# Sixteen weight tensors for one, router logits from unnormalised rows, another order of a step, and a subtraction moved from VectorE to GpSimd, in a graph layer followed by a mixture of experts

## The chip, the cores and the metric

The kernel runs on one core of a Trainium2 chip. A core has a matrix engine (TensorE, in the rows PE for matmuls and PEld for its weight loads), VectorE (DVE), ScalarE (ACT), GpSimd (POOL) and SyncE (SP), each with its own stream of instructions, and DMA queues. The streams are tied together by semaphores that the kernel writes out by hand. The metric is the device time of one execution in microseconds (us).

## The reference, cut to what matters

64 graphs of 128 nodes with 128 features pass a message-passing layer, written here as the kernel takes it, with a layernorm ahead and a residual behind it; then every node is a token of a mixture of 8 expert FFNs, of which it uses the best two.

```
u = layernorm(x)                            # per node, eps 1e-5
h = u @ W_msg;  msg = (A^T h) / deg         # A: 128x128 adjacency of the graph, deg = column sums
x2 = relu(u @ W_upd + msg + bias) + x
xt = layernorm(x2)
logits = xt @ Wr + br                       # 8 experts; softmax, the best two, their weights renormalised
xn = (xt - mean(xt)) * rsqrt(var(xt) + eps)
y_e = gelu((xn * g_e + b_e) @ W1_e + b1_e) @ W2_e + b2_e       # 128 -> 512 -> 128
out = x2 + sum over the two experts of weight_e * y_e
```

## The kernel before

**Two stages.** Stage A runs the graph layer and the routing and writes every token, with its two destinations, into a table `rows` in DRAM that has a segment for each expert. Stage B reads the segments in tiles of 128 rows, two tiles to a pair and 69 pairs in all, and runs the FFN of the tile's expert. Stage B starts when the last rows of stage A have landed and the tile tables are made.

**Stage A** goes in 8 groups of 8 graphs. Each engine has a function `step(j)` and calls it for j = -3 to 11; the pipeline over groups stands in the group numbers that the parts of a step take. Two groups make a batch, for which routing and places in the segments are worked out. In words, the parts that the change touches:

- ScalarE: copies the transposed normalised x from PSUM (`XNT`, L566) and the products x@[W_upd|W_msg] (`UH`, L548) of group j+1; normalises x2 of group j-1 again (`XT`, L558); writes its fp16 high half into the token rows `SR` (L575); turns the integer adjacency into floats (`AF`, L582); normalises x of group j+2 (`XN`, L587); copies the transposed XT from PSUM (`XTT`, L593); takes the root of the variances of group j, and of x of group j+3 (`root`, L615). In four steps it also writes the high halves of the FFN weights (L601, L603).
- VectorE: makes 1/root of the step before (`inverse_roots`, L1031 to L1048), the residual x2 (L1065, L1071) and statistics of group j, statistics of x of group j+3, the places of one batch (L1082 to L1115) and the routing of another (L1121 to L1165), and the fp16 low half of group j-1 in `SR` (`low_of_tokens`, L1078: XT minus high half). In the first steps it scales the expert weights for the layernorm's gain (`w1_factors`).
- TensorE: ranks of a batch, then for group j+1 the transposes of XN (L680), the products (L692 to L694) and the messages (L701); then for group j-1 the transposes of XT (L713) and the logits (L723). In steps -1 and 0 it also multiplies W1 by the layernorm factors (`w1_products`, L669).
- GpSimd: token numbers into `SR`; `back` (two products of 128x8 numbers, L479 and L483, that undo a scale for the logits); the scatter of group j-4, 64 tokens' worth of columns in 8 indirect DMA writes per group (L465), which waits for the places of its batch; and one power per batch (L498).

`XT` has one buffer: group n is written there only when the low half of group n-1 has been made from it.

**Stage B** has a loop of 8 pairs (one turn) on each engine: 7 turns as a hardware loop after 8 pairs written out, then 3 pairs and a few conditional ones. On TensorE a pair is 4 transposes, 24 matmuls of `up` (two tiles k, four quarters c of the hidden dimension, three products of fp16 halves each; L807 to L809) and 26 of `down` for the pair two before it (L820 to L825). The expert of a tile is known only at run time, so each weight address is worked out in registers of TensorE: `load_experts` loads four expert numbers (L771), `w2_places` and `w1_places` make one address per use (`lower_ap`). These stand in the middle of `up` and of `down`, between k=0 and k=1, and once more at the start of each turn (`first_of`). ScalarE (L626, L632), VectorE (L1288, L1296) and GpSimd (L506, L514) follow with gelu, halves, sums and indirect writes.

All fp16 weights lie in one tensor, `weights[128, 4, 4, 8, 128]` (part, quarter, expert, column). Before the weights are made, its memory holds the factors of `w1_products`, as fp32.

## Time and profile before

| | |
|---|---|
| time, median of 3 runs | 555.24 us (553.37 to 556.55) |
| the profiled execution: time | 553.77 us |
| the profiled execution: span of the trace | 551.8 us |
| stage A, up to the end of the last scatter | 0 to 236.2 us |
| tile tables | 236.2 to 243.6 us |
| stage B | 243.6 to 552 us |
| busy share of the span: PE, DVE, ACT, POOL | 69%, 54%, 49%, 41% |
| TensorE's granted clock over the span | 0.869 of full |

The span is that of the trace, about 2 us shorter than the time of the same execution. A busy share is an average over two stages that have nothing in common, so it is read by stage only.

### The profile page before, as it was taken

Reading aid. Unit: us, or ns where it says so; the run is one execution under the profiler, and the core shown is the slowest. Engines: PE = TensorE matmul, PEld = TensorE weight load, DVE = VectorE, ACT = ScalarE, POOL = GpSimd, SP = SyncE. Lnnn points to the kernel's source line nnn. Section 1 sums busy time; section 2 is a strip of 40 time slices with the busy share of each in tenths; the row PEclk is TensorE's granted clock in tenths of the full one; section 3 lists DMA queues with packets and bytes.
Section 4 is the critical chain, followed back from the end, with each engine's and each line's share of the span. In section 5 each row is a group of like instructions: output and inputs, shape, how many; then the busy total and the mean of one; then the engine's idle time right before and its main releaser. Section 6 shows DMA issues by size and latency. Waiting matters only on the chain.

```text
span 551.8 us, 13932 instructions
## 1 busy us (share of the span) xinstructions
PE 379.4 (69%) x4396; PEld 318.2 (58%) x4397; DVE 298.4 (54%) x928; ACT 268.8 (49%) x377; POOL 226.8 (41%) x260
## 2 busy tenths in 40 slices
PE   1899596697685410037778787787877878788852
PEld 1544375575574310036677676776767767677742
DVE  5437885875789714405544445544455445545532
ACT  4346755866875400016545365454554645455540
POOL 4000000227638776702445354453444444534434
PEclk9989967876885555559999899998999989999998
DMA  9912211202102162243444344343333323323201
GB/s 235 351 35 78 73 43 47 79 30 79 50 29 100 49 215 96 100 120 109 137 129 125 109 127 137 113 134 108 116 86 94 97 83 99 105 84 98 64 29 27
DMA packets 50069, 55.43 MB, mean 100 GB/s; under 512 B 6579, under 2 KB 42837, under 8 KB 50032
## 3 DMA queue, kind: packets, MB, share of 16 engines
q1 hardware_dynamic: 39760, 32.33, 21.0%
q0 software_dynamic: 8608, 21.51, 10.9%
q10 hardware_dynamic: 1664, 1.13, 0.7%
q8 instruction: 19, 0.31, 0.3%
q14 instruction: 18, 0.15, 0.1%
HBM read 31.42 MB, written 24.60 MB: 102 GB/s over the span
## 4 chain that ended last, share of the span: by engine, by line
PE 48%; issue 21%; POOL 15%; DVE 7%; ACT 6%; DMA 2%; SPq 1%; POOLq 0%; DVEq 0%; ACTq 0%
POOL rows L465 12%; PE zz L807 8%; PE zz L809 6%; PE zz L808 6%; PE msg L823 5%; PE msg L824 5%; PE msg L825 5%; PE zz L692 2%; PE msg L820 2%; POOL rt L498 2%; ACT XN L587 2%; PE bank L781 2%; DMA X<-in_x 1%; PE msg L781 1%; DVE UH L1065 1%
## 5 line engine op out<-in xcount | busy, mean ns | idle before, releaser
L626 ACT ACTIVATE zz<-zz,sc 128x1024 f32<-128x1024 f32 x69 | 75.1, 1088 | 193.1 <-PE zz L809 193.1
L807 PE MATMUL zz<-XN,weights 128*128 128x128 f16 x552 | 102.5, 223 | 51.4 <-issue 44.8
L1296 DVE SCALAR_TENSOR_TENSOR SR<-msg,SR 128x128 f32<-128x128 f32 x138 | 42.1, 346 | 129.7 <-PE msg L825 129.6
L506 POOL DMA_INDIRECT rows<-SR x70 | 68.9, 985 | 98.3 <-DVE SR L1296 87.5
L808 PE MATMUL zz<-XN,weights 128*128 128x128 f16 x552 | 102.0, 222 | 0.0
L809 PE MATMUL zz<-XN,weights 128*128 128x128 f16 x552 | 102.0, 222 | 0.0
L823 PE MATMUL msg<-weights,w1f 128*128 x552 | 101.9, 222 | 0.0
L824 PE MATMUL msg<-weights,w1f 128*128 x552 | 101.8, 222 | 0.0
L825 PE MATMUL msg<-weights,ADJ 128*128 x552 | 101.6, 222 | 0.0
L514 POOL DMA_INDIRECT out_rows<-SR x68 | 66.8, 982 | 77.5 <-DVE SR L1296 66.5
L1288 DVE SCALAR_TENSOR_TENSOR ADJ<-zz,sc,w1f 128x1024 f16<-128x1024 f32 x69 | 88.0, 1276 | 12.0 <-ACT w1f L632 12.0
L807 PEld LDWEIGHTS zz<-XN,weights 128*128 x552 | 54.7, 99 | 64.0 <-issue 57.1
L465 POOL DMA_INDIRECT rows<-SR,pos x64 | 68.0, 1063 | 41.2 <-DVE pos L1115 23.1
L632 ACT ACTIVATE w1f<-zz,sc 128x1024 f16<-128x1024 f32 x69 | 76.8, 1113 | 3.9
L823 PEld LDWEIGHTS msg<-weights,w1f 128*128 128x128 f16 x552 | 55.0, 100 | 0.0
L809 PEld LDWEIGHTS zz<-XN,weights 128*128 x552 | 55.0, 100 | 0.0
L824 PEld LDWEIGHTS msg<-weights,w1f 128*128 128x128 f16 x552 | 55.0, 100 | 0.0
L808 PEld LDWEIGHTS zz<-XN,weights 128*128 x552 | 54.9, 100 | 0.0
L825 PEld LDWEIGHTS msg<-weights,ADJ 128*128 128x128 f16 x552 | 54.9, 99 | 0.0
L692 PE MATMUL zz<-wgnn,XNT 128*128 128x256 f32 x128 | 46.3, 495 | 3.9 <-DVE bias L921 1.9
L723 PE MATMUL zz<-wr,XTT 128*128 128x8 f32 x128 | 26.5, 345 | 24.9 <-ACT XTT L593 22.3
L723 PEld LDWEIGHTS zz<-wr,XTT 128*128 128x128 f32 x128 | 25.8, 308 | 27.1 <-ACT XTT L593 19.0
(207 smaller groups left out, 598.0 us busy)
## 6 DMA issues: line engine op xcount, KB each, us to landing
SR<-rows SPq DMA_DIRECT2D x138, 132.0 KB, 2.1
X<-in_x SPq DMA_DIRECT2D x8, 512.0 KB, 4.2
ADJ<-in_adj SPq DMA_DIRECT2D x8, 512.0 KB, 3.9
w1f<-in_L_ffn_W SPq DMA_DIRECT2D x1, 2048.0 KB, 11.4
rows<-SR POOLq DMA_INDIRECT x70, 2.5
out_rows<-SR POOLq DMA_INDIRECT x68, 2.3
rows<-padrow SPq DMA_DIRECT2D x8, 132.0 KB, 3.2
rows<-SR,pos POOLq DMA_INDIRECT x64, 2.4
```

Of the source, the lines that this page charges most:

```text
L465: pool.indirect_dma_start(rows[:, :], bass.IndirectOffsetOnAxis(ap=pos[:, b % 2, k:k + 1], axis=0), SR[:, n % SLOTS_SR, g, :], None).then_ ...
L506: pool.indirect_dma_start(rows[:, :], bass.IndirectOffsetOnAxis(ap=R[:, q, POSB:POSB + 1].bitcast(I32), axis=0), R[:, q, :], None, bounds_ ...
L514: pool.indirect_dma_start(out[:, :], bass.IndirectOffsetOnAxis(ap=R[:, q, TOK:TOK + 1].bitcast(I32), axis=0), R[:, q, RES:RES + D], None, ...
L626: nc.scalar.activation(zz[u % 2][:], zz[u % 2][:], ACT.Gelu, scale=sc[:, 2:3]).then_inc(g_ready, 1)
L632: nc.scalar.activation(hh[:, u % DEEP], zz[u % 2][:], ACT.Copy, scale=sc[:, 5:6]).then_inc(hh_ready, 1)
L807: mm(z, wh, xt[:, u % DEEP, 2 * k], start=True, stop=False)
L808: mm(z, wh, xt[:, u % DEEP, 2 * k + 1], start=False, stop=False)
L809: last = mm(z, w1l[c][:, bass.ds(ex[k], 1), :], xt[:, u % DEEP, 2 * k], start=False, stop=True)
L823: mm(y, hh[:, u % DEEP, at_c], w2h[c][:, bass.ds(ex[k], 1), :], start=False, stop=False)
L824: mm(y, hh[:, u % DEEP, at_c], w2l[c][:, bass.ds(ex[k], 1), :], start=False, stop=False)
L825: last = mm(y, hl[:, u % DEEP, at_c], w2h[c][:, bass.ds(ex[k], 1), :], start=False, stop=(c == C - 1))
L1288: stt(hl[:, u % DEEP], zz[u % 2][:], sc[:, 5:6], hh[:, u % DEEP], ALU.mult, ALU.subtract)\
```

## The change

1. Each of the 16 blocks (part, quarter) of `weights` becomes a tensor of its own, `w1h0` to `w2l3`, [128, 8, 128]. The layernorm factors lie in two of them in halves.
2. The logits are made from transposed x2 itself, not from its normalised form: the router's weights are multiplied by a centring matrix once (`centre`, one matmul in the set-up), and `route` multiplies by the scale that is left. `back` on GpSimd goes.
3. The parts of a step stand in another order on TensorE, ScalarE and VectorE: the root of group j is taken right after `UH` and `XT`, the transposes and logits are those of group j and not of j-1, VectorE takes statistics of x of group j+4 and not of j+3, places and routing of a batch come one step sooner, and the residual goes by halves. Stage A has one more step at the start (j = -4).
4. `low_of_tokens` goes from VectorE to GpSimd, behind the scatter of the step; the power of a batch comes one step sooner.

```diff
-        weights = sb("weights", [P, 4, C, E, P], F16)
-        w1h, w1l, w2h, w2l = ([weights[:, k, c] for c in range(C)] for k in range(4))
+        w1h, w1l, w2h, w2l = ([sb(f"{name}{c}", [P, E, P], F16) for c in range(C)]
+                              for name in ("w1h", "w1l", "w2h", "w2l"))
         small_rows = sb("small_rows", [2 * E, P], F32)
-        small_cols = sb("small_cols", [P, 2 * E], F32)
+        small_cols = sb("small_cols", [P, 3 * E], F32)
...
-        mmat = weights[:, 0].rearrange("p c e n -> p (c e n)").bitcast(F32)[:, 0:E * P]\
-            .rearrange("p (e n) -> p e n", e=E)
-        last_of = weights[0:E, 1].rearrange("p c e n -> p (c e n)").bitcast(F32)[:, 0:E * P]\
-            .rearrange("p (e n) -> p e n", e=E)
+        def as_factors(w):
+            return w[:].rearrange("p e n -> p (e n)").bitcast(F32).rearrange("p (e n) -> p e n", e=HE)
+
+        mmat = [as_factors(w1h[k]) for k in range(2)]
+        last_of = [as_factors(w1l[k])[0:E] for k in range(2)]
+        centre = as_factors(w2l[0])[:, 0]
         b2sc = XNT[0:2].rearrange("p h n -> p (h n)").rearrange("p (e n) -> p e n", e=E)
         b2hi32 = UH[0:2].rearrange("p g d -> p (g d)")[:, 0:E * D].rearrange("p (e n) -> p e n", e=E)
...
             def scatter(n):
                 b = n // PAIR
                 pool.wait_ge(pos_ready, b + 1)
+                pool.wait_ge(xlow_ready, n + 1)
...
+            def low_of_tokens(n):
+                pool.wait_ge(xhigh_ready, n + 1)
+                high, low = (half[:, :, 0:P - 1] for half in halves(SR[:, n % SLOTS_SR]))
+                pool.tensor_tensor(low, XT[:, :, 0:P - 1], high, ALU.subtract).then_inc(xlow_ready, 1)
...
-            def back(n):
-
-                pool.wait_ge(r2_ready, 2 * (n + 1))
...
-                pool.tensor_tensor(vr2[:], ve[:, n % 2, 1], r3[:, n % 2, 1], ALU.mult).then_inc(back_ready, 1)
...
-                pool.tensor_tensor(back2[:, n % 4], vr2[:], r3[:, n % 2, 0], ALU.mult).then_inc(back_ready, 1)
...
-                if group(j - 1):
-                    back(j - 1)
...
                 if group(j - 4):
                     scatter(j - 4)
-                b = batch(j, 3)
+                if group(j - 1):
+                    low_of_tokens(j - 1)
+                b = batch(j, 2)
                 if b is not None:
                     pool.wait_ge(gap_ready, b + 1)
...
-                    act.wait_ge(x2_ready, 2 * m)
+                    act.wait_ge(x2_ready, 2 * m - 1 + k // 2)
...
-                        act.wait_ge(xt_done, 2 * n)
...
+                if group(j):
+                    roots(j)
+                    turned_rows(j)
...
-                if group(j - 1):
-                    for h in range(2):
-                        act.wait_ge(xt_done, 2 * (j - 1) + h + 1)
-                        nc.scalar.activation(XTT[:, h], bank[h], ACT.Copy).then_inc(xtt_ready, 1)
...
+                if j < 0 and has_roots(j):
+                    roots(j)
...
-                if 4 <= j < 4 + C:
-                    c = j - 4
+                if 5 <= j < 5 + C:
+                    c = j - 5
...
-                if has_roots(j):
...
+
+            def turn_normalized(m):
                 if m >= 1:
                     pe.wait_ge(uh_ready, 4 * m)
-                if m >= 3:
-                    pe.wait_ge(xtt_ready, 2 * (m - 2))
+                if m >= 2:
+                    pe.wait_ge(xtt_ready, 2 * (m - 1))
...
+            def turn_rows(n):
+                for h in range(2):
+                    pe.wait_ge(x2_ready, 2 * n + h + 1)
+
+                    pe.wait_ge(uh_ready, 4 * (n + 1) + h + 2 if group(n + 1) else 4 * STEPS)
+                    for g in range(HG):
+                        last = nc.tensor.transpose(bank[h][:, g * P:(g + 1) * P],
+                                                   SR[:, n % SLOTS_SR, h * HG + g, RES:RES + D], ident[:])
+                    last.then_inc(xt_done, 1)
+
             def logits(n):
-                for h in range(2):
-                    pe.wait_ge(xt_ready, G * n + HG * (h + 1))
-                    if h == 0:
-                        pe.wait_ge(uh_ready, 4 * min(n + 3, STEPS))
-                        if n >= 1:
-                            pe.wait_ge(xtt_ready, 2 * n)
-                    for g in range(HG):
-                        last = nc.tensor.transpose(bank[h][:, g * P:(g + 1) * P], XT[:, h * HG + g, :], ident[:])
-                    last.then_inc(xt_done, 1)
...
-                        last = mm(bank[LG][:, gg * E:(gg + 1) * E], XTT[:, h, g * P:(g + 1) * P], wr[:],
+                        last = mm(bank[LG][:, gg * E:(gg + 1) * E], XTT[:, h, g * P:(g + 1) * P], small_cols[:, 2 * E:],
...
-                b = batch(j, 4)
+                if group(j + 1):
+                    turn_normalized(j + 1)
+                b = batch(j, 3)
                 if b is not None:
                     ranks(b)
                 if b == BATCHES - 1:
                     totals()
+                if group(j + 1):
+                    products(j + 1)
+                if group(j):
+                    turn_rows(j)
                 if group(j + 1):
                     messages(j + 1)
                 if j == -2:
                     small_columns()
                 if -1 <= j <= 0:
                     w1_products(range((j + 1) * 4, (j + 2) * 4))
-                if group(j - 1):
-                    logits(j - 1)
+                if group(j):
+                    logits(j)
 
             stage_a(step)
 
...
+                v.wait_ge(setup_pe, 2)
+                nc.vector.tensor_copy(small_cols[:], bank[7][:, 0:3 * E]).then_inc(cols_ready, 1)
...
-                stt(w1l[c], w1f[:, :, c * P:(c + 1) * P], sc[:, 3:4], w1h[c], ALU.mult, ALU.subtract)\
+                stt(w1l[c][:], w1f[:, :, c * P:(c + 1) * P], sc[:, 3:4], w1h[c][:], ALU.mult, ALU.subtract)\
...
-                for g in range(G):
-                    stt(UH[:, g, 0:D], messages_of(g)[:, 0:D], dg[:, 2, g:g + 1], UH[:, g, 0:D],
-                        ALU.mult, ALU.add).then_inc(msg_used, 1)
...
+                    for g in range(h * HG, (h + 1) * HG):
+                        stt(UH[:, g, 0:D], messages_of(g)[:, 0:D], dg[:, 2, g:g + 1], UH[:, g, 0:D],
+                            ALU.mult, ALU.add).then_inc(msg_used, 1)
...
-            def low_of_tokens(j):
-                v.wait_ge(xhigh_ready, j + 1)
-                high, low = (half[:, :, 0:P - 1] for half in halves(SR[:, j % SLOTS_SR]))
-                tt(low, XT[:, :, 0:P - 1], high, ALU.subtract).then_inc(xlow_ready, 1)
...
+                once = r3[:, b * PAIR % 4:b * PAIR % 4 + PAIR, 0, :].unsqueeze(3).to_broadcast([P, PAIR, G, E])
+                tt(l.rearrange("p (r g) e -> p r g e", r=PAIR),
+                   bank[LG][:, 0:BG * E].rearrange("p (r g e) -> p r g e", r=PAIR, g=G), once, ALU.mult)\
                     .then_inc(lg_used, 1)
...
+                if has_roots(j) and j < 0:
+                    inverse_roots(j)
+                if has_roots(j - 1) and j > 0:
                     inverse_roots(j - 1)
                 if group(j):
...
-                n = j + 3
+                n = j + 4
...
+                if j == 3:
+                    scales()
+                b = batch(j, 3)
                 if b == BATCHES - 1:
                     tails()
...
-                b = batch(j, 3)
+                b = batch(j, 2)
...
-                if group(j - 1):
-                    low_of_tokens(j - 1)
...
+                if j == -4:
+                    v.wait_ge(consts, N_EARLY)
+                    ts(centre, ident[:], -1.0 / P, None, ALU.add).then_inc(centre_ready, 1)
```

On TensorE, inside `up` of stage B, what stands between the last matmul of tile k=0 and the first of k=1. Before (the rows named ISA work out an address in registers):

```order
L809 MATMUL zz<-XN,weights 128x128
L771 ISA
L771 TENSOR_LOAD experts
L794 ISA
L797 ISA x8
L807 MATMUL zz<-XN,weights 128x128
```

Now:

```order
L830 MATMUL zz<-XN,w1l 128x128
L792 ISA
L792 TENSOR_LOAD experts
L815 ISA
L818 ISA
L815 ISA
L818 ISA
L828 MATMUL zz<-XN,w1h 128x128
```

The nine register instructions after the load have become four. The eight of `w1_places` (L790), in the middle of `down` and at the start of each turn, have become four as well.

On ScalarE, one step in the middle of stage A, from the last part of `XT` of group j-1 to `XNT` of group j+2 in the next step. Before:

```order
L558 ACTIVATE XT<-SR,nm,r 128x128 x2
L575 ACTIVATE SR<-XT 128x8x127
L582 ACTIVATE AF<-ADJ 128x1024
L587 ACTIVATE XN<-X,nm,r 128x128 x8
L593 ACTIVATE XTT<-zz 128x512 x2
L615 ACTIVATE root<-ve 128x24
L566 ACTIVATE XNT<-zz 128x512 x2
```

Now:

```order
L555 ACTIVATE XT<-SR,nm,r 128x128 x2
L568 ACTIVATE root<-ve 128x24
L575 ACTIVATE XTT<-zz 128x512 x2
L594 ACTIVATE SR<-XT 128x8x127
L601 ACTIVATE AF<-ADJ 128x1024
L606 ACTIVATE XN<-X,nm,r 128x128 x8
L582 ACTIVATE XNT<-zz 128x512 x2
```

The root has moved from the end of the step to ahead of the high half, `AF` and `XN`; `XTT` behind it is now that of group j.

On GpSimd, a step in the middle of stage A with the power of a batch. Before:

```order
L471 IOTA SR 128x8
L479 TENSOR_TENSOR vr<-ve,r 128x8
L483 TENSOR_TENSOR back<-vr,r 128x8
L465 DMA rows<-SR,pos 133248x264 x8
L498 TENSOR_TENSOR rt<-euler,rt 128x16
```

Now, with the scatter of the next step:

```order
L480 IOTA SR 128x8
L469 DMA rows<-SR,pos 133248x264 x8
L475 TENSOR_TENSOR SR<-XT,SR 128x8x127
L496 TENSOR_TENSOR rt<-euler,rt 128x16
L480 IOTA SR 128x8
L469 DMA rows<-SR,pos 133248x264 x8
```

The two small products are gone, the subtraction of a 128x1016 tile stands behind each scatter, and the power comes one step earlier, ahead of the scatter of the other batch's second group.

## Rows read from the trace of the kernel before

**Rows 1.** Windows: length, busy PE, PEld, DVE, ACT, POOL, PEclk, DMA share, GB/s.

```profile
0.00:119.00 119.00, 90.01 (x364) 59.18 (x365) 79.75 (x385) 66.36 (x142) 11.30 (x44) 0.87 0.36 109
119.00:236.20 117.20, 55.00 (x307) 44.25 (x306) 70.12 (x268) 50.63 (x99) 79.84 (x78) 0.62 0.25 89
243.60:552.00 308.40, 233.53 (x3722) 214.16 (x3719) 148.09 (x275) 151.79 (x138) 135.71 (x138) 0.97 0.34 101
311.20:314.60 3.40, 3.40 (x33) 3.40 (x34) 0.00 (x0) 1.87 (x2) 0.00 (x0) 0.50 0.40 119
```

**Rows 2.** Waits in 300 to 500 us: us in total, times, longest.

```profile
ACT zz L626 <- PE zz L809: 95.1, 47, 4.4
POOL rows L506 <- DVE SR L1296: 49.6, 24, 5.3
PE zz L807 <- issue: 33.2, 47, 1.0
PE bank L781 <- issue: 8.7, 6, 1.6
```

**Rows 3.** Timeline of PE inside one pair: start us, us, instruction, idle time before it.

```profile
331.54 0.22 PE L809 MATMUL zz<-XN,weights 128*128 128x128 f16 x1
332.57 0.23 PE L807 MATMUL zz<-XN,weights 128*128 128x128 f16 x1 [0.82 <-issue]
...
333.92 0.22 PE L825 MATMUL msg<-weights,ADJ 128*128 x1
334.05 0.23 PE L820 MATMUL msg<-b2t,ones 128*128 x1
```

**Rows 4.** Lines L797 (331.35 to 332.56 us, then all) and L771: ns min/median/max, starts.

```profile
L797 PEldq FUSED_REGOPS  x8: 74/74/74, 331.5 to 332.4; - x8
L797 PEldq FUSED_REGOPS  x552: 74/74/74, 250.8 to 540.9; - x184
L771 PEldq TENSOR_LOAD <-experts x73: 329/333/582, 241.4 to 539.4; - x73
```

**Rows 5.** Timeline of ACT in stage A: `XNT` two and seven, and one step.

```profile
53.58 0.59 ACT L566 ACTIVATE XNT<-zz 128x512 f32<-128x512 f32 x1
...
113.77 0.60 ACT L566 ACTIVATE XNT<-zz 128x512 f32<-128x512 f32 x1 [5.99 <-PE zz L680]
...
127.01 1.05 ACT L593 ACTIVATE XTT<-zz 128x512 f32<-128x512 f32 x2
...
130.04 0.21 ACT L615 ACTIVATE root<-ve 128x24 f32<-128x24 f32 x1
132.21 0.60 ACT L566 ACTIVATE XNT<-zz 128x512 f32<-128x512 f32 x1 [1.95 <-PE zz L680]
...
153.31 0.60 ACT L566 ACTIVATE XNT<-zz 128x512 f32<-128x512 f32 x1 [3.65 <-PE zz L680]
```

**Rows 6.** Timelines of PE and ACT in the first steps.

```profile
26.47 0.59 PE L669 MATMUL bank<-w1f,weights 128*128 128x512 f32 x1
...
35.41 0.20 ACT L615 ACTIVATE root<-ve 128x8 f32<-128x8 f32 x1
```

**Rows 7.** Groups of POOL and DVE by line: busy us, mean ns, idle before, releaser.

```profile
L465 POOL DMA_INDIRECT rows<-SR,pos x64 | 68.0, 1063 | 41.2 <-DVE pos L1115 23.1 <-issue 18.1
L498 POOL TENSOR_TENSOR rt<-euler,rt 128x16 f32<-128x16 f32 x4 | 12.9, 3223 | 9.6 <-DVE rt L1147 9.6
L435 POOL MEMSET b2t<- 128x1024 f16 x1 | 1.0, 951 | 0.0
L446 POOL IOTA rev<- 128x128 f32 x1 | 0.3, 341 | 0.0
L1078 DVE TENSOR_TENSOR SR<-XT,SR 128x1016 f16<-128x1016 f32 x8 | 9.7, 1215 | 9.9 <-ACT SR L575 9.9
```

**Rows 8.** Timeline of POOL: first and last scatter of stage A.

```profile
119.25 1.31 POOL L465 DMA_INDIRECT rows<-SR,pos  x1 [9.66 <-DVE pos L1115]
...
235.22 0.96 POOL L465 DMA_INDIRECT rows<-SR,pos  x1 [0.30 <-issue]
```

More of the change, by code:

```diff
@@ L239, in stage_a @@
         def stage_a(step):
-            for j in range(-3, STEPS + 4):
+            for j in range(-4, STEPS + 4):
                 step(j)
@@ L272, in steps_before @@
         def steps_before(j, some):
-            return sum(some(i) for i in range(-3, j))
+            return sum(some(i) for i in range(-4, j))
         def has_roots(j):
@@ L437, in _ @@
             const(pool.memset(amax[:], 0.0))
-            const(pool.memset(last_of, 0.0))
+            for k in range(2):
+                const(pool.memset(last_of[k], 0.0))
             settle()
@@ L444, in _ @@
                                      pattern=[[0, P]], channel_multiplier=1))
-            const(pool.tensor_copy(last_of[:, :, P - 1], ident[0:E, 0:E]))
+            for k in range(2):
+                const(pool.tensor_copy(last_of[k][:, :, P - 1], ident[0:E, k * HE:(k + 1) * HE]))
             const(pool.iota(rev[:], pattern=[[0, BG], [-1, E]], base=E, channel_multiplier=0,
@@ L555, in normalize_again, with roots, turned_rows @@
                     if n >= 1:
-                        act.wait_ge(xt_done, 2 * n)
                         act.wait_ge(xlow_ready, n)
                 nc.scalar.activation(XT[:, g], SR[:, n % SLOTS_SR, g, RES:RES + D], ACT.Identity,
-                                     bias=nm[:, n % 2, 1, g:g + 1], scale=r3[:, n % 2, 1, g:g + 1]).then_inc(xt_ready, 1)
+                                     bias=nm[:, n % 2, 1, g:g + 1], scale=r3[:, n % 4, 1, g:g + 1]).then_inc(xt_ready, 1)
+            def roots(j):
+                if group(j):
+                    act.wait_ge(ve2_ready, 2 * (j + 1))
+                if group(j + 3):
+                    act.wait_ge(ve1_ready, j + 4)
+                if group(j - 1):
+                    act.wait_ge(r2_ready, 2 * j)
+                if group(j + 2):
+                    act.wait_ge(r1_ready, 2 * (j + 3))
+                nc.scalar.activation(root[:, lines(j)], ve[:, j % 2, lines(j)], ACT.Sqrt).then_inc(root_ready, 1)
+            def turned_rows(n):
+                for h in range(2):
+                    act.wait_ge(xt_done, 2 * n + h + 1)
+                    if n >= 1:
+                        act.wait_ge(lg_done, 2 * n)
+                    nc.scalar.activation(XTT[:, h], bank[h], ACT.Copy).then_inc(xtt_ready, 1)
             def step(j):
@@ L681, in messages, with products @@
                     last.then_inc(xnt_done, 1)
+            def products(m):
                 if m == 0:
@@ L756, in step @@
                     w1_products(range((j + 1) * 4, (j + 2) * 4))
[L757 to L758 removed]
+                if group(j):
+                    logits(j)
             stage_a(step)
@@ L1036, in inverse_roots @@
                 done.wait(m)
-                last = stt(r3[:, i % 2, at], u, 1.5, y, ALU.add, ALU.mult)
+                last = stt(r3[:, i % 4, at], u, 1.5, y, ALU.add, ALU.mult)
                 if group(i):
```

88 lines of the change are left out of this document (33 added, 55 removed).

## The prediction

> **What bounds the kernel now.** I read the windows by stage first, because a share over the whole span mixes two programs. Stage B, 243.6 to 552 us, is 56% of the span: PE is busy 233.5 of 308.4 us there, POOL 135.7, ACT 151.8, DVE 148.1 [rows 1]. Then the waits of its middle: ACT waits for PE's `up` (95.1 us in 47 pairs), POOL for VectorE, which waits for PE [rows 2]. PE itself waits for no engine. Its idle time is "issue", in which nothing that the profile shows is missing: 33.2 us in 47 pairs ahead of L807, and 8.7 us in 6 turns ahead of L781 [rows 2]. The reader should see that the bound of stage B is PE's stream, register work included: L807 starts 1.03 us after the matmul ahead of it in the program, where matmuls otherwise follow each other at 0.056 us (332.57 to 333.92 us holds 24 such steps) [rows 3]. In that hole the eight address instructions of L797 start from 331.5 to 332.4 us, 0.13 us apart, right behind the load of the expert numbers (0.33 us) [rows 4]. A pair takes 4.27 us on average (L797 first and last start, 250.8 and 540.9 us, 68 steps apart [rows 4]).
>
> Stage A ends with the last scatter at 235.22 + 0.96 = 236.2 us [rows 8]. In its second half POOL is busiest, 79.8 of 117.2 us [rows 1], and waits 23.1 us for the places that VectorE makes [rows 7], 9.66 us of it ahead of the first scatter at 119.25 us [rows 8]. Those places hang on a period of ACT's steps: `XNT` of group 2 starts at 53.58 us and of group 7 at 153.31, 19.9 us a step, with 2 to 6 us of idle time ahead of `XNT` [rows 5]. PE is far from its limit in that half (55 of 117 us [rows 1]).
>
> **Addresses on TensorE, stage B.** In mid-`up`, nine instructions become four: five fewer at 0.1325 us (0.9 us over the seven steps of L797, read closer) [rows 4] is 0.66 us a pair. I take all of it, because the hole has nothing else in it: the load (0.33 us) stays, then four instructions (0.53), then the matmul. In mid-`down` eight become four, but those run ahead under the queued matmuls: the hole there is 0.13 us against 0.056 [rows 3], so it gives 0.07 at most. Together 0.73 us by 69 pairs = 50.4 us. The same four fewer at the start of each turn stand in the 8.7 us of 6 waits [rows 2] with nothing over them: 4 x 0.1325 = 0.53 us by 8 turns = 4.2 us. Stage B: **-54.6 us**, to a mean pair of about 3.5 us.
>
> Is there another bound before that? Per pair POOL has two indirect writes, which its 135.71 us by 69 put at 1.97 us and their issue gaps at 0.3 each (18.1 us over the 60 gaps of the scatter [rows 7]), 2.6 us; ACT is busy 2.2, DVE 2.15 (their windows by 69 [rows 1]). All stay under 3.5. Their chain from the end of `up` to `down` two pairs later has two pair times. Bounds of the term: if every hole closed, a pair would be 54 x 0.056 = 3.04 us, and the loss from the low clock (a granted clock of 0.50, which is the 1.2 GHz level, for 33 matmuls in 3.40 us behind the wrap of a turn, 0.103 us each [rows 1]) could go as well: a mean clock of 0.97 over 308.4 us means at most 18.5 us at the low level and 9 us lost. That is (4.27 - 3.04) x 69 = 85 us, of which I allow 68, since the load and four instructions must stay. At the low end the hole is ended by something besides the registers and half of 54.6 comes.
>
> **Order of a step, stage A.** Before, the root is the last instruction of ACT's step (130.04 us [rows 5]), and all that VectorE makes of it, the new normalisation of x2 and x, starts when ACT has nothing left to do; this is the idle time ahead of the next `XNT`. Now the root stands right behind `XT`, and the high half, `AF` and `XN` (over 5 us) cover VectorE's work. ACT's own work in a step with weight copies is 113.77 to 130.25 = 16.5 us [rows 5], 14.4 without the two copies (2.0 us, between `XTT` and the root). So a step lies between 14.4 and today's 19.9 us. Five steps at 14.4 are 72; one holds weight copies (+2); two have ranks ahead of the products on PE, and each waits for the load of x one group further ahead, for which I allow 4.7: 78.7 us, 15.7 a step.
>
> Against that, a loss at the start. At j = -1 VectorE now makes the root's inverse and statistics of X(3) before the factors of W1, so PE's `w1_products`, at 26.47 us before, can start no sooner than a root that stood at 35.41 us before [rows 6], now somewhat sooner, as it no longer follows the eight copies. I take 34.7 us, near the late end of 26.5 to 35.4, and 3 us more for what stands behind on VectorE: `XNT` of group 2 moves from 53.6 to 64.8 us. With 78.7 us behind it `XNT` of group 7 stands at 143.5 (153.3 before).
>
> **GpSimd, stage A.** The two products of `back` go (0.4 us a step, under waits: nothing). `low_of_tokens` comes, which VectorE does in 1.215 us [rows 7]. No row has a GpSimd operation of two wide inputs. Lower end: 0.95 us, what it takes to write 128x1024 fp16 [rows 7]; upper end: 0.341 us for 128 fp32 numbers of an iota [rows 7], less some 0.13 of fixed time, gives 1.65 ns a number and 1.7 us for 1016; with a second input read I go to 2.1 us and allow 2.7. I take **2.1**.
>
> The row on VectorE shows 1.2 ns an element for this shape. The Trainium skill, GPSIMD Engine Reference, section 3.1 (Elementwise, side by side), states that a tensor_tensor on GpSimd takes about twice as long as on VectorE (1.96 times at 2048 fp32 elements); an estimate from that page is 2.4 us, by which stage A would be about 1 us longer than my sum. No run here shows it yet.
>
> POOL's order from the high half of group 5 (`XNT` of group 7 plus about 10.5 us of `UH`, `XT`, root, `XTT` and the high half: 154 us) is: three subtractions (6.3), two powers (3.2 each [rows 7], 6.4) and five scatters. A scatter is eight issues of 1.063 us [rows 7] with 0.3 us between, 10.9 us, or 10.1 at the 0.96 us of the undisturbed ones [rows 8]; 10.5 by five is 52.5. With 1 us for waits that makes 220 to 221 us. The waits for places go (23.1 us), since the power of a batch now runs ahead of a scatter of the other batch. The other chain, POOL never waiting from a first scatter at 108 us (`low` of group 2 at 108.8, two steps of 15.7 behind 64.8), is 108 + 84 + 10.5 + 9.6 = 212, so ACT's period still sets the end. Stage A: **-15 us**, between 203 us (undisturbed scatters, subtractions of 0.95) and 240 (a period of 19.9 and the late start).
>
> The smaller edits cost nothing that is seen: the centring matmul of 8 columns and the wider copy of `small_cols` lie under the first loads, and the centring lets PE take x2 without `XT`. If that cover is gone they cost under 1 us.
>
> **Sum.** The profiled execution took 553.8 us (span 551.8 and about 2 around it); 553.8 - 54.6 - 15.2 = 484.0. The median of the runs lies 1.5 us above that execution, so **486 us**.
>
> **Rivals.** (A) *Stage A gives nothing.* ACT's period shrinks less than I say, because the late start, the wait of the next `XT` for GpSimd's subtraction (which stands behind a scatter of 10.5 us, and `XT` has one buffer) and the loads of x take it back. For it: the 11 us at the start are certain in direction, and POOL's queue is new on that path. Against: a subtraction behind a scatter ends some 13 us after the scatter began, less than a step. Time 553.8 - 54.6 + 1.5 = 500, up to 508 with a stage A longer by 8.
> (B) *PE closes all of it.* Shorter holes also keep the clock, and matmuls follow almost without a hole: -68 for stage B, 472. For it: the falls follow the wraps' waits. Against: the load and four instructions remain.
> (C) *The addresses aren't the bound.* The hole is set by the load or by the queue behind it, and stage B gains little: 553.8 - 15 + 1.5 = 540. Against: nine instructions fill the hole end to end.
> (D) *Slower.* PE runs at the low granted clock in the denser loop. A pair at 0.103 us a matmul [rows 1] is 5.6 us, 2.3 more than 3.3; 69.8 us of gain are eaten when 30 of 69 pairs run so, and all 69 would give about 640 us. Against: 0.97 in the loop now, with 3 us of unbroken matmuls in each pair, and a fall only behind a long wait.
>
> **How the numbers follow.** The forecast itself 0.55, its own range 476 to 497 (stage A between 212 and 231, stage B -50 to -60); (A) 0.22, (B) 0.15, (C) 0.04, (D) 0.02, and 0.02 for a failure of some other kind. 468 to 508 leaves out (C), (D), the rest and the tail of (B), some 0.15. About 0.5% (2.8 us) is what a measurement of this kernel can tell from no change. Faster 0.97: all of the forecast, (A), (B) and (C); same 0.01; slower 0.02, (D).
>
> **What would show it.** In the profile after: four register instructions in mid-`up`, the next matmul about 0.4 us after the last, pairs at 3.3 to 3.5 us; the waits ahead of L781 down by 0.5 us each; the granted clock near 0.97. In stage A: `w1_products` near 35 us, `XNT` of groups 2 and 7 near 65 and 143 us, a subtraction of about 2.1 us on POOL, no long wait of the scatters for places, and the last scatter near 220 us. I am wrong if the hole stays near 1 us, if ACT's period stays at 19 us, or if the subtractions take several times 2 us, since three of them lie behind 154 us.

## The result, and the profile after

The changed kernel takes 488.24 us (median of 4 runs, 483.34 to 495.17) where the kernel before took 554.31 in the same series: a ratio of 0.878, with a 95% interval of 0.870 to 0.886. The profiled execution took 488.53 us with a span of 486.7 (before 553.77 and 551.8), so 65.1 us of span went. The forecast was 486. The windows by stage say where they went (the columns of [rows 1]):

```profile
0.00:119.00 119.00, 92.94 (x372) 56.64 (x373) 76.22 (x366) 63.41 (x135) 17.35 (x42) 0.80 0.33 106
119.00:232.05 113.05, 52.10 (x300) 39.36 (x300) 75.83 (x283) 53.05 (x105) 87.56 (x75) 0.63 0.27 96
239.50:486.70 247.20, 222.02 (x3718) 212.81 (x3716) 147.78 (x275) 151.88 (x138) 135.03 (x138) 0.97 0.42 126
```

Stage B took 308.4 us [rows 1] and takes 247.2, 61.2 less where I had written 54.6. Stage A ended at 236.2 us [rows 8] and ends at 232.05, 4.1 less where I had written 15. Both lie just outside the ranges that I gave them (stage A's end at 212 to 231 us, stage B -50 to -60). Two errors of opposite sign met in a sum that looks right, and that they cancel is luck.

**Stage B.** The waits of 300 to 500 us, the counterpart of [rows 2] (the stretch now reaches to the end of the stage):

```profile
ACT zz L632 <- PE zz L830: 58.5, 51, 5.0
POOL out_rows L512 <- DVE SR L1313: 40.4, 31, 4.9
POOL rows L504 <- DVE SR L1313: 20.5, 20, 2.3
PE bank L802 <- issue: 4.0, 6, 0.7
PE zz L828 <- issue: 1.5, 6, 0.3
```

PE's waits for nothing in the middle of `up` are nearly gone (33.2 us before), those at the start of a turn are halved (8.7 before). ScalarE and GpSimd wait less, because PE comes sooner (for GpSimd's other write of a pair, `out_rows`, the wait was 45.8 us before). The timeline of PE inside a pair, the counterpart of [rows 3], and the register instructions by line, the counterpart of [rows 4] (PEldq is TensorE's instruction stream):

```profile
330.82 0.22 PE L846 MATMUL msg<-w2h,ADJ 128*128 x1
330.88 0.22 PE L841 MATMUL msg<-b2t,ones 128*128 x1
...
332.44 0.22 PE L830 MATMUL zz<-XN,w1l 128*128 128x128 f16 x1
332.66 0.23 PE L828 MATMUL zz<-XN,w1h 128*128 128x128 f16 x1
```

```profile
L818 PEldq FUSED_REGOPS  x138: 60/67/79, 246.3 to 474.5; - x138
L811 PEldq FUSED_REGOPS  x276: 42/74/79, 237.8 to 465.8; - x138
L792 PEldq TENSOR_LOAD <-experts x73: 327/338/616, 237.2 to 473.7; - x73
```

The hole in `up`, from the start of the last matmul of k=0 to that of the first of k=1, is 0.22 us here. Over all pairs between 300 and 430 us its median is 0.93 us before (31 pairs) and 0.13 now (39). The hole in `down` was 0.13 and is 0.056, which is no hole. A pair's median goes from 3.98 to 3.15 us.

Summed over the whole of stage B, from start to start of matmuls, the holes in `up` go from 59.5 to 12.7 us, those in `down` from 10.8 to 5.0, and the gaps ahead of a pair's transposes, where the starts of the turns stand, from 15.7 to 10.0. That is 58.3 us. The other 3 lie between `up` and `down` and in the clock:

```profile
250.00:520.00 270.00, 214.14 (x3426) 196.38 (x3427) 136.79 (x255) 139.66 (x127) 122.70 (x125) 0.98 0.37 108
...
245.00:460.00 215.00, 204.58 (x3506) 196.03 (x3506) 140.09 (x259) 144.64 (x132) 125.26 (x128) 1.00 0.46 138
```

Inside the loop the granted clock was 0.98 before (the first row), with three falls to 0.50 behind starts of turns, at 311, 380 and 448 us; the changed kernel (the second row) has none. Over the whole stage both means are 0.97, since the changed kernel's low stretches stand at the start of the stage and in its tail.

**Stage A.** PE in the first steps, ScalarE's `XNT` of groups 2 and 7 with the step of group 7 behind it, and GpSimd (the counterparts of [rows 5, 6, 8]):

```profile
30.77 2.07 PE L679 MATMUL bank<-w1f,w1h 128*128 128x512 f32 x2 [7.72 <-DVE w1h L955]
...
58.00 1.02 PE L679 MATMUL bank<-w1f,w1h 128*128 128x512 f32 x2
```

```profile
75.30 0.60 ACT L582 ACTIVATE XNT<-zz 128x512 f32<-128x512 f32 x1 [4.62 <-PE zz L690]
...
151.84 1.07 ACT L582 ACTIVATE XNT<-zz 128x512 f32<-128x512 f32 x2
154.91 0.60 ACT L546 ACTIVATE UH<-zz 128x512 f32<-128x512 f32 x1 [2.00 <-PE zz L706]
...
157.24 0.60 ACT L546 ACTIVATE UH<-zz 128x512 f32<-128x512 f32 x1 [0.97 <-PE zz L706]
...
164.06 1.05 ACT L594 ACTIVATE SR<-XT 128x1016 f16<-128x1016 f32 x1
```

```profile
118.10 1.31 POOL L469 DMA_INDIRECT rows<-SR,pos  x1 [0.19 <-issue]
...
165.19 2.12 POOL L475 TENSOR_TENSOR SR<-XT,SR 128x1016 f16<-128x1016 f32 x1 [5.58 <-ACT SR L594]
...
231.09 0.96 POOL L469 DMA_INDIRECT rows<-SR,pos  x1 [0.30 <-issue]
```

Five steps between `XNT` of group 2 and of group 7 take 76.5 us, 15.3 each, where they took 19.9: parts 2 and 3 of the change together do what they were said to do. They were not run apart, so what each of them gives is not shown. The end is late because the start is: `XNT` of group 2 stands at 75.3 us, 21.7 us later than before, where I had allowed 11. Ahead of it PE waits 7.7 us for the factors of W1, and then two of the first products take 2.07 us, where two of the next step take 1.02. The windows of PE in that stretch, with busy time and granted clock:

```profile
31.00:47.00 16.00, 16.00 (x17) 3.96 (x18) 13.30 (x49) 1.89 (x4) 0.00 (x0) 0.50 0.11 33
...
20.00:55.00 35.00, 27.27 (x64) 11.81 (x63) 18.22 (x78) 10.51 (x21) 0.00 (x0) 0.66 0.25 80
```

PE is busy for all of 31 to 47 us and the granted clock is 0.50, the 1.2 GHz level. From 20 to 55 us it is 0.66; in the kernel before the same work (20 to 54 us) ran at 0.95.

### The profile page after: what moved, and what is told of

It is laid out like the page before. It is cut to its first block, busy times and chain, and to the rows that moved or that the text cites. A ratio compares the mean times of both kernels' runs of the same rounds, so it can differ in the third digit from the quotient of the medians.

```text
span 486.7 us, 13307 instructions
## 1 busy us (share of the span) xinstructions
PE 368.3 (76%) x4398; PEld 309.8 (64%) x4399; DVE 300.3 (62%) x923; ACT 268.3 (55%) x377; POOL 239.9 (49%) x254
## 4 chain that ended last, share of the span: by engine, by line
PE 56%; POOL 20%; issue 11%; ACT 5%; DVE 4%; DMA 2%; SPq 0%; POOLq 0%; ACTq 0%; DVEq 0%
POOL rows L469 14%; PE zz L828 8%; PE zz L830 6%; PE zz L829 6%; PE msg L846 6%; PE msg L845 6%; PE msg L844 6%; PE zz L704 3%; POOL SR L475 3%; POOL rt L496 3%; PE bank L802 2%; PE msg L841 2%; PE msg L802 1%; PE zz L679 1%; PE zz L680 1%
## 5 line engine op out<-in xcount | busy, mean ns | idle before, releaser
L828 PE MATMUL zz<-XN,w1h 128*128 128x128 f16 x552 | 102.4, 224 | 9.5 <-DVE XN L1318 5.1
L830 PE MATMUL zz<-XN,w1l 128*128 128x128 f16 x552 | 102.1, 223 | 0.0
L829 PE MATMUL zz<-XN,w1h 128*128 128x128 f16 x552 | 102.0, 223 | 0.0
L844 PE MATMUL msg<-w2h,w1f 128*128 x552 | 100.6, 220 | 0.0
L845 PE MATMUL msg<-w2l,w1f 128*128 x552 | 100.5, 220 | 0.0
L846 PE MATMUL msg<-w2h,ADJ 128*128 x552 | 100.5, 220 | 0.0
L1305 DVE SCALAR_TENSOR_TENSOR ADJ<-zz,sc,w1f 128x1024 f16<-128x1024 f32 x69 | 88.0, 1275 | 13.6 <-ACT w1f L638 13.5
L828 PEld LDWEIGHTS zz<-XN,w1h 128*128 x552 | 55.0, 100 | 17.2 <-issue 8.1
L829 PEld LDWEIGHTS zz<-XN,w1h 128*128 x552 | 55.2, 100 | 0.0
L830 PEld LDWEIGHTS zz<-XN,w1l 128*128 x552 | 55.2, 100 | 0.0
L844 PEld LDWEIGHTS msg<-w2h,w1f 128*128 128x128 f16 x552 | 54.5, 99 | 0.0
L845 PEld LDWEIGHTS msg<-w2l,w1f 128*128 128x128 f16 x552 | 54.4, 99 | 0.0
L846 PEld LDWEIGHTS msg<-w2h,ADJ 128*128 128x128 f16 x552 | 54.4, 98 | 0.0
## 6 DMA issues: line engine op xcount, KB each, us to landing
w1f<-in_L_ffn_W SPq DMA_DIRECT2D x1, 2048.0 KB, 10.8
```

The source lines that it names most:

```text
L828: mm(z, wh, xt[:, u % DEEP, 2 * k], start=True, stop=False)
L829: mm(z, wh, xt[:, u % DEEP, 2 * k + 1], start=False, stop=False)
L830: last = mm(z, w1l[c][:, bass.ds(ex[k], 1), :], xt[:, u % DEEP, 2 * k], start=False, stop=True)
L844: mm(y, hh[:, u % DEEP, at_c], w2h[c][:, bass.ds(ex[k], 1), :], start=False, stop=False)
L845: mm(y, hh[:, u % DEEP, at_c], w2l[c][:, bass.ds(ex[k], 1), :], start=False, stop=False)
L846: last = mm(y, hl[:, u % DEEP, at_c], w2h[c][:, bass.ds(ex[k], 1), :], start=False, stop=(c == C - 1))
```

## The experiments

Theory: stage B gains by the address instructions alone, and stage A lost most of its gain at the start, to late factors and a low clock. Each ratio is to the kernel before on the same chip, with its 95% interval. Code cuts are marked with `...`, and line numbers shift a little between the kernels.

**1. The weight tensors alone.** The kernel before with only this and what follows from it:

```diff
-        weights = sb("weights", [P, 4, C, E, P], F16)
-        w1h, w1l, w2h, w2l = ([weights[:, k, c] for c in range(C)] for k in range(4))
+        w1h, w1l, w2h, w2l = ([sb(f"{name}{c}", [P, E, P], F16) for c in range(C)]
+                              for name in ("w1h", "w1l", "w2h", "w2l"))
```

(The factors of W1 lie in halves, as in the changed kernel.) Expected: 

> The kernel before with the sixteen weight tensors alone; the order of a step, the logits and the subtraction stay as before. Theory: all of stage B's gain (308.4 to 247.2 us, 61 us) comes from the fewer address instructions on TensorE, so the time falls by 61 us to about 493 us (0.889 of before), with the last scatter still near 236 us. Rival: stage B gains also from what the rest of the change does (where stage A leaves the queues and the clock); then less than 55 us of the 61 is seen here, 500 us or more.

Measured: 491.48 us, 0.886 (0.880 to 0.892), span 488.6; the last scatter ends at 235.3 us, and stage B:

```profile
240.50:488.60 248.10, 221.69 (x3726) 212.70 (x3726) 148.27 (x276) 151.91 (x138) 135.72 (x138) 0.97 0.43 127
```

From the same starting point (the first tile's transposes) stage B is 310.4 us before, 249.5 in the changed kernel and 248.1 here. So one line of declarations makes all of stage B's gain. Everything else in the change is worth some 3 us: in the changed kernel the last scatter ends 3.3 us sooner, and its median is 3.2 us lower (488.24 and 491.48). The times alone don't show it, since they come from two series, and the intervals of the ratios (0.870 to 0.886 and 0.880 to 0.892) overlap.

**2. and 3. Half of the instructions back.** The changed kernel with W1 in one tensor again (eight instructions in the middle of `down` and at the start of a turn), or W2 (nine in the middle of `up`):

```diff
-        w1h, w1l, w2h, w2l = ([sb(f"{name}{c}", [P, E, P], F16) for c in range(C)]
-                              for name in ("w1h", "w1l", "w2h", "w2l"))
+        w1 = sb("w1", [P, 2, C, E, P], F16)
+        w1h, w1l = ([w1[:, k, c] for c in range(C)] for k in range(2))
+        w2h, w2l = ([sb(f"{name}{c}", [P, E, P], F16) for c in range(C)] for name in ("w2h", "w2l"))
```

```diff
-        w1h, w1l, w2h, w2l = ([sb(f"{name}{c}", [P, E, P], F16) for c in range(C)]
-                              for name in ("w1h", "w1l", "w2h", "w2l"))
+        w2 = sb("w2", [P, 2, C, E, P], F16)
+        w1h, w1l = ([sb(f"{name}{c}", [P, E, P], F16) for c in range(C)] for name in ("w1h", "w1l"))
+        w2h, w2l = ([w2[:, k, c] for c in range(C)] for k in range(2))
```

Expected of W1: 

> The changed kernel with the eight W1 blocks in one tensor again, so eight address instructions and not four in the middle of down and at the start of a turn; the middle of up keeps its four. Theory of the prediction: those in the middle of down run under queued matmuls, 0.07 us a pair and 0.53 us a turn, 9 us in all (span 496 us). Rival: TensorE's instruction stream works a limited way ahead of the matmuls, and what it loses in down it lacks in up, so the hole in up grows by 0.2 us or more a pair: 18 us or more in all (span 505 us or more), with a hole of 0.4 us or more in the middle of up although nothing changed there.

Expected of W2: 

> The changed kernel with the eight W2 blocks in one tensor again, so nine address instructions and not four in the middle of up; down and the start of a turn keep four. Both theories: five more at 0.1325 us in a hole that has nothing else in it, 0.66 us a pair, 45 us (span 532 us), pairs of 3.7 us. If the price of the nine were hidden in part by the queue, less than 35 us.

Measured with W1 in one: 502.58 us, 0.907 (0.900 to 0.914), span 500.3, stage B 264.3 us, 14.8 more. The hole in `down` is 0.13 again, and the hole in `up`, where nothing was changed, has a median of 0.25 and not 0.13:

```profile
331.63 0.22 PE L831 MATMUL zz<-XN,w 128*128 128x128 f16 x1
331.88 0.23 PE L829 MATMUL zz<-XN,w 128*128 128x128 f16 x1
...
333.23 0.22 PE L847 MATMUL msg<-w2h,ADJ 128*128 x1
333.36 0.23 PE L842 MATMUL msg<-b2t,ones 128*128 x1
```

Measured with W2 in one: 525.01 us, 0.944 (0.937 to 0.950), stage B 284.5 us, 35.0 more, at the same mean clock of 0.97. The hole in `up` has a median of 0.76:

```profile
342.57 0.22 PE L831 MATMUL zz<-XN,w1l 128*128 128x128 f16 x1
343.30 0.23 PE L829 MATMUL zz<-XN,w1h 128*128 128x128 f16 x1 [0.51 <-issue]
```

Of the two theories on `down` the rival has the mechanism, register work in one place lengthening the hole in the other, and neither has the size: 14.8 us lies between 9 and 18. Summed over the stage, 6.2 us of it lie in `down` itself, 5.2 ahead of the transposes, where the starts of the turns stand, and only 3.2 in `up`. Both theories gave 45 us for W2, and it was 35: five more instructions of 0.1325 us are 0.66 us, and the holes in `up` grew from 12.7 to 47.6 us over the 69 pairs, 0.51 us each. Each half back alone costs 49.8 us in all, both together 60.9. This fits an instruction stream that runs some way ahead of the matmuls (I call that stretch the lead): the first of the register work in one place costs nothing, and what exceeds the lead is the hole.

**4. The addresses moved apart.** That last reading is tested here. In the kernel of experiment 5 (factors first), the addresses of W2 are made one pair sooner, in the middle of `down`:

```diff
                 def read_ahead():
                     following.extend(load_experts(i + 1))
-                    w2_places(ex[2:4])
+
+                def places_ahead():
+                    w1_places(following[0:2])
+                    w2_places(following[2:4])
...
-                    down(i - LAG, (u - LAG) % TURNS, ex[2:4], lambda: w1_places(following[0:2]))
+                    down(i - LAG, (u - LAG) % TURNS, ex[2:4], places_ahead)
```

(`first_of` makes them too.) Expected: 

> Factors first, and the addresses of W2 are made a pair sooner, behind those of W1 in the middle of down, so that in the middle of up the load of the experts stands alone. Theory (TensorE's instruction stream works some way ahead of the matmuls and a hole is what the register work of one place exceeds that by): the hole in up goes from 0.12 to 0.06 us and less, the hole in down stays at 0.13 us or less although seven instructions stand there, a pair takes about 3.08 us and not 3.15, 4 us in all (span 465 us beside 469). Rival (each instruction costs its time wherever it stands): the hole in down grows by 0.4 us, and the pair is no faster.

Measured: 466.84 us, 0.844 (0.839 to 0.849); span 463.9, and stage B, from the first transposes, 243.7 us, beside 248.9 and 246.9 in the two traces of factors first alone, the second of which was taken on the same chip. The pair's median is 3.02 us, which is 54 matmuls at 0.056, and neither place has a hole, though seven register instructions stand between these two rows of `down` (the load stands between the two of `up`):

```profile
342.31 0.22 PE L846 MATMUL msg<-w2h,ADJ 128*128 x1
342.37 0.22 PE L841 MATMUL msg<-b2t,ones 128*128 x1
...
343.93 0.22 PE L830 MATMUL zz<-XN,w1l 128*128 128x128 f16 x1
343.99 0.22 PE L828 MATMUL zz<-XN,w1h 128*128 128x128 f16 x1
```

The theory holds in the middle of a pair, and its hole in `down` was too wary. At the start of a turn the rival holds: there too the addresses of W2 are made now, four register instructions more, and the wait ahead of the transposes is 0.52 us longer (factors first alone in the first row, this kernel in the second):

```profile
300.16 0.38 PE L802 MATMUL bank<-ident,SR 128*128 128x128 f16 x4 [0.72 <-issue]
...
299.16 0.38 PE L802 MATMUL bank<-ident,SR 128*128 128x128 f16 x4 [1.24 <-issue]
```

So of 8.2 us that leave the holes in `up` (12.3 to 4.1, beside the trace on the same chip) the gaps ahead of the transposes take 4.1 back.

**5. The factors of W1 in time.** The changed kernel with one call moved on VectorE:

```diff
             def step(j):
                 stats1 = Nothing()
+                if j == -1:
+                    w1_factors()
                 if has_roots(j) and j < 0:
                     inverse_roots(j)
...
                 if j == -1:
-                    w1_factors()
                     nc.vector.tensor_copy(ident16[:], ident[:]).then_inc(ident16_ready, 1)
```

Expected: 

> The changed kernel with one move on VectorE: in step -1 the factors of W1 stand ahead of the inverse root and the statistics of X(3), as they did before the change. Theory: stage A lost its gain at the start, since TensorE waited 7.7 us for the factors and then ran the first eight factor products at the low clock (2.07 us each where they took 1.02); with the factors there in time the products start near 22 us at 1.02 us each, XNT of group 2 stands near 60 us and not 75, and the last scatter near 220 us and not 232, span 475 us. Rival: the clock does not come back with the wait gone; the products keep 2.07 us, XNT of group 2 comes at about 67 us and the last scatter at 226 us. Second rival: the end of stage A hangs on something else, and the last scatter stays within 3 us of 232.

Measured: 470.05 us, 0.843 (0.836 to 0.851), span 469.0; the changed kernel takes 488.24.

```profile
23.27 1.02 PE L679 MATMUL bank<-w1f,w1h 128*128 128x512 f32 x2
...
29.49 1.12 PE L679 MATMUL zz<-w1f,w1h 128*128 128x512 f32 x2
```

```profile
54.23 0.60 ACT L582 ACTIVATE XNT<-zz 128x512 f32<-128x512 f32 x1 [3.28 <-PE zz L690]
...
137.14 1.06 ACT L582 ACTIVATE XNT<-zz 128x512 f32<-128x512 f32 x2
```

```profile
213.92 0.96 POOL L469 DMA_INDIRECT rows<-SR,pos  x1 [0.30 <-issue]
```

The last scatter ends at 214.9 us, 17 us sooner than in the changed kernel and 5 sooner than the theory said. Run again in five rounds (

> The kernel with factors first once more, beside the next on the same chip and in more rounds: 470 us, last scatter near 215 us.

) it took 471.46 us, 0.852 (0.848 to 0.856), with the last scatter at 214.3. `XNT` of group 2 is 21 us sooner than in the changed kernel and that of group 7 only 15, since the five steps take 16.6 us each here and not 15.3.

The clock falls here too, for about 3 us, although PE has no wait between 20 and 50 us; 20 to 55 us has a mean of 0.92:

```profile
32.00:35.00 3.00, 3.00 (x11) 1.98 (x9) 2.93 (x12) 1.49 (x3) 0.00 (x0) 0.50 0.01 3
```

In the kernel before it fell in the same place, from 34.7 to 38.1 us.

**6. Late, but not idle.** To part the lateness from the clock, TensorE transposes the identity while it waits for the factors, 28 times and then 66:

```diff
+                if j == -1:
+                    for g in range(66):
+                        nc.tensor.transpose(bank[LG][:, 0:P], ident[:], ident[:])
                 if -1 <= j <= 0:
                     w1_products(range((j + 1) * 4, (j + 2) * 4))
```

Expected of 28: 

> The changed kernel with 28 transposes of the identity on TensorE (nobody reads them) ahead of the first factor products, about 6.9 us at full clock, in the 7.7 us in which it waits for the factors; nothing starts sooner by it. Theory: the first products are slow because TensorE was idle ahead of them; they still start near 31 us and take 1.02 to 1.12 us, XNT of group 2 comes about 8 us or more sooner (67 us or less) and the last scatter near 224 us, span 478 us. Rival: the clock has nothing to do with the idle time ahead; the products keep 2.07 us and the last scatter stays within 3 us of 232.

Expected of 66: 

> As the kernel with the fill, but with 66 transposes, since the 28 took only 3.2 us and left TensorE idle for 4.7 us; 66 are some 7.6 us at full clock and leave under 1 us. Theory (idle time ahead brings the clock down): the first eight factor products start near 31 us and take 1.02 to 1.12 us each, XNT of group 2 comes at 67 us or sooner, the last scatter at 225 us or sooner. Rival (the clock has nothing to do with that idle time): 2.07 us each, last scatter within 3 us of 232.

Measured with 28: 489.5 us, 0.879 (0.870 to 0.888). They took 3.2 us and left 4.7 idle. The clock fell all the same, within the first products, `XNT` of group 2 came at 74.5 us, and the last scatter ended at 234.6. The fill was too short to tell anything. With 66: 480.22 us, 0.865 (0.859 to 0.871).

```profile
31.04 1.12 PE L679 MATMUL bank<-w1f,w1h 128*128 128x512 f32 x2 [0.53 <-DVE w1h L958]
33.15 1.13 PE L679 MATMUL zz<-w1f,w1h 128*128 128x512 f32 x2
35.26 1.84 PE L679 MATMUL bank<-w1f,w1h 128*128 128x512 f32 x2
39.03 2.08 PE L679 MATMUL zz<-w1f,w1h 128*128 128x512 f32 x2
```

```profile
66.20 1.24 ACT L582 ACTIVATE XNT<-zz 128x512 f32<-128x512 f32 x2 [2.53 <-PE zz L690]
```

The products start as late as ever, and the first ones run at the high level. `XNT` of group 2 comes at 66.2 us, 9 us sooner, and the last scatter ends at 225.7. So of the 21 us between 54.2 (factors in time) and 75.3, some 9 come back with the fill. From the first product to `XNT` of group 2 it is 31.0 us with the factors in time (23.27 to 54.23), 35.2 with the fill of 66 and 44.5 in the changed kernel: the late start itself is 7.5 us (the products begin at 30.8 and not 23.3), the slow stretch behind it 13.5, of which the fill leaves 4.2.

The theory holds for the first products only: the clock falls again at 36 us, although PE had not stopped for more than 0.53 us since the messages ahead of the fill.

```profile
35.60:49.00 13.40, 13.40 (x25) 5.51 (x23) 9.15 (x37) 3.35 (x6) 0.00 (x0) 0.50 0.13 39
```

As experiment 5 shows, it falls near there without any wait as well. What differs is how long it then stays low: to 35 us with the factors in time, to 49 with the fill, to 52 in the changed kernel. What brings it down at 32 and 36 us, and what keeps it down, stays open.

**7. The subtraction on VectorE again.** In the changed kernel, and in the kernel of experiment 5, `low_of_tokens` stands at the end of VectorE's step, and not behind GpSimd's scatter:

```diff
-                if group(j - 1):
-                    low_of_tokens(j - 1)
                 b = batch(j, 2)
                 if b is not None:
                     pool.wait_ge(gap_ready, b + 1)
...
+                if group(j - 1):
+                    low_of_tokens(j - 1)
                 if j == -4:
                     v.wait_ge(consts, N_EARLY)
```

Expected in the changed kernel: 

> The changed kernel with the subtraction on VectorE again, at the end of its step; the scatter still waits for it. Theory: three subtractions of 2.1 us lie between the high half of group 5 and the last scatter on GpSimd, so the last scatter comes about 6 us sooner, near 226 us, and the span is 480 us. Rival: VectorE reaches the subtraction only behind the step's statistics and routing, later than GpSimd did, so XT or the scatters wait for it and the last scatter stays within 2 us of 232 or comes later.

Of the changed kernel beside it: 

> The changed kernel once more, on the same chip as the three beside it, as their yardstick: 484 to 492 us, and the factor products again at about 31 us and 2.07 us each.

Expected with the factors first: 

> The factors ahead as in the kernel with factors first, and the subtraction on VectorE as well. Theory: with an early start GpSimd is the busiest engine of stage A's second half (last scatter at 214.9 us), and five subtractions of 2.1 us off it, less the waits of 3 to 5 us that it still has, bring the last scatter to about 207 us, span 462 us. Rival: the end hangs on VectorE's places and on ScalarE's step, and VectorE's 1.2 us more a step eat the gain; last scatter within 2 us of 215, span 468 us or more.

And once more in five rounds: 

> The kernel with factors first and the subtraction on VectorE once more: by the traces (last scatter 6.7 us sooner) about 464 us; by the medians so far no difference from factors first alone, 470 us.

Measured in the changed kernel: 483.77 us, 0.872 (0.865 to 0.879), beside 487.81, 0.872 (0.862 to 0.883) of the changed kernel itself; the last scatter ends at 228.9 us beside 231.7, with

```profile
157.83 1.07 ACT L575 ACTIVATE XNT<-zz 128x512 f32<-128x512 f32 x2
```

`XNT` of group 7 comes 6 us later (151.56 in the run beside it). Of ScalarE's waits between 75 and 160 us there is one that the changed kernel doesn't have, for VectorE's residual:

```profile
ACT UH L539 <- DVE SR L1086: 6.6, 2, 3.4
```

So GpSimd's queue is shorter by three subtractions, 6 us, and VectorE's longer step, which ScalarE waits for, takes half of it back. With the factors first: 471.68 us, 0.850 (0.844 to 0.857), and in five rounds 468.39, 0.846 (0.841 to 0.851). The last scatter ends 6.7 us sooner than with the subtraction on GpSimd, and 5.5 in the repeat (208.2 beside 214.9, 208.8 beside 214.3):

The last scatter in the repeat:

```profile
207.81 0.96 POOL L469 DMA_INDIRECT rows<-SR,pos  x1 [0.30 <-issue]
```

By the traces the subtraction was better off on VectorE by 3 us in the changed kernel and by 6 in the one with an early start. The times alone don't settle it: in the changed kernel both ratios are 0.872, with the factors first 0.846 and 0.852 have intervals that overlap, and in the first series (0.850 and 0.843) the order was the other way round.

The lowest median is that of the factors first with the addresses moved apart, 466.84 us, 0.844 of the kernel before and some 21 us under the changed kernel; its interval overlaps with those of the two kernels above. That version with the subtraction on VectorE as well was not tried.

## Why the prediction was right, and where it was not

**The mid-`up` hole: 0.66 us a pair forecast, 0.68 measured** (46.8 us over the 69 pairs). Nine instructions end to end were the hole, and four are left. What the step missed is the lead: in the changed kernel four instructions and the load, some 1.1 us together, leave a hole of 0.13, so most of them run while earlier matmuls are still executing, and W2's nine alone cost 35 us and not 45.5.

**Mid-`down`, 0.07 us a pair, and the start of a turn, 0.53 us: near in what these places gave, short as the price of W1's instructions.** The holes in `down` gave 5.8 us (4.8 forecast); six waits at the start of a turn fell from 8.7 to 4.0 us, 0.8 us each and not 0.53. But with W1's eight back alone the stage loses 14.8 us and not 9, and the hole in `up` grows from 0.13 to 0.25: work that I took as hidden under queued matmuls used up the lead of the next place. Stage B's sum was 54.6 and is 61.2, half-way to rival (B) with its 68.

**The clock in the loop: a term that I left out and (B) had.** I let the falls behind the starts of turns stand. The loop before has three, at 33 matmuls of 0.103 us instead of 0.056 each [rows 1], 1.6 us a fall, some 5 us as an estimate; the changed kernel has none from 245 to 460 us, but two in its tail, which take part of it back.

**ACT's step: right.** 15.7 us forecast, 15.3 measured, against 19.9. It is not a constant: with the early start of experiment 5 it is 16.6.

**The late start: the term that was mis-sized, 11.2 us forecast, 21.7 measured.** The products start at 30.8 us, sooner than the 34.7 that I took; the error is in what follows. From there to `XNT` of group 2 I had 30.1 us, and it takes 44.5. The slow clock behind the wait was not in the sum, though [rows 1] showed a fall behind the wrap of a turn. Keeping TensorE busy gave 9 us of it back (experiment 6). That this lands at 66.2 us, near my 64.8, is chance: a start 3.7 us sooner than mine and a second fall that I did not have. A low clock cost time again at the end: the last products of stage A ran slowly too (`UH` 2.3 us apart in the step of group 7), so the high half of group 5 was done 13.3 us behind `XNT` of group 7 and not 10.5. On this the Trainium skill, TensorE: Matmul & The Clock Gate, Loop structure matters more than you think, warns that a long wait between matmuls drops the engine to its lower clock. The trace agrees at 30.8 us. The falls at 36 us of experiment 6 and at 32 us of experiment 5 came without such a wait, so the prediction's "a fall only behind a long wait" does not hold in stage A.

**GpSimd: right in every duration, and the path as forecast.** The subtraction took 2.12 us (2.1), and from it to the end of the last scatter 66.9 us passed (66). The waits for places went. That the 2.1 was met is in part luck, since its last step, from 1.7 to 2.1 for a second input, had no row behind it. The Trainium skill, GPSIMD Engine Reference, section 3.1, gave a factor of 1.96 over VectorE at 2048 fp32 elements and with it an estimate of 2.4 us; the measured factor for this shape, with an fp16 operand and result, is 2.12 by 1.215, 1.74.

**The sum.** Stage A fell short by 11.1 us, of which the late start explains 10.5 and the slow last step 2.8, less 2.2 by faster steps; stage B gave 6.6 more. Stage A came out near rival (A) and stage B half-way to (B), and I had not priced both at once. Rivals (C) and (D) did not come: the address instructions were the bound (experiments 1 to 3), and the clock in the loop is 1.00 at a pair of 3.15 us.

## What to carry to other kernels

Count the register instructions on TensorE's stream as work of that engine, and look at how an address comes about: with a run-time index, sixteen uses of blocks of one tensor took eight instructions here, and four or two where each block was a tensor of its own. What matters is how much of it stands in one place, because a stretch of it runs ahead of the matmuls for nothing; at the start of a turn, where it stood in the open, each instruction cost its time. And when the order of a pipeline is changed, follow its first two steps apart from the steady ones: one early wait on TensorE, with the slow clock behind it, cost 21.7 us, nearly all of the 23 that the new order gave back in five steps.

## What was not expected of the hardware

- Register instructions on TensorE start 0.1325 us apart, and the stream runs ahead of the matmuls: seven of them in a row between two matmuls left no hole (0.056 us) in experiment 4, where nine behind a load left 0.93. At the start of a turn four more of them cost 0.52 us.
- The granted clock fell to 0.50 in the set-up products at 36 us, with PE stopped for no more than 0.53 us ahead (experiment 6). When they followed the messages at once (experiment 5) they all ran at the high level, and it fell right behind them, at 32 us, with no stop at all, but only to 35 us. These runs don't show why.
